# Second expert layer in blocks of 128 rows, with the sync engine loading rows, weights and bias

**Trace summary.** How to read it: one execution, slowest core, us unless ns; L and a number is a source line. 1 busy time by engine, 2 the same in 40 slices (tenths; PEclk the granted TensorE clock), 3 DMA queues, 4 the chain that set the end, 5 groups by cost and what they waited for, 6 DMA issues and landing times. The chain is left out here.

```text
span 2117.7 us, 32558 instructions
## 1 busy us (share of the span) xinstructions
PE 1693.8 (80%) x10528; PEld 1326.7 (63%) x10528; DVE 1353.9 (64%) x3349; ACT 963.6 (45%) x1124; POOL 413.3 (20%) x439
## 2 busy tenths in 40 slices
PE   4589788998884786659999967983897895998485
PEld 2244455555553675659999956872555784998474
DVE  4644799999997434565666664447326445788355
ACT  2433899999991242333333313331332443655121
POOL 1000000000001445211333345661001001022234
PEclk9799999999995699879999988995996998999697
DMA  2887322222271125650000005542000001211232
GB/s 84 336 314 287 88 59 58 58 58 58 58 126 40 46 75 157 181 156 1 11 10 11 15 18 174 191 157 65 0 0 23 0 0 27 56 36 34 82 86 57
DMA packets 157312, 174.28 MB, mean 82 GB/s; under 512 B 72981, under 2 KB 136335, under 8 KB 153125
## 3 DMA queue, kind: packets, MB, share of 16 engines
q1 hardware_dynamic: 142845, 136.91, 22.7%
q0 software_dynamic: 13808, 33.86, 4.9%
q10 hardware_dynamic: 576, 2.52, 0.3%
HBM read 125.00 MB, written 50.91 MB: 83 GB/s over the span
## 5 line engine op out<-in xcount | busy, mean ns | idle before, releaser
L713 ACT ACTIVATE head_loop_step<-head_loop_scores,head_loop_bigd 128x1664 fp8e4<-128x1664 f32 x232 | 371.1, 1671 | 18.7 <-DVE head_loop_masked L736 17.1
L778 PE MATMUL psum<-head_loop_masked,head_loop_parts 128*102 128x512 fp8e4 (+1 forms) x1664 | 329.2, 350 | 52.4 <-DVE head_loop_masked L736 50.9
L778 PEld LDWEIGHTS psum<-head_loop_masked,head_loop_parts 128*102 128x102 bf16 x1664 | 185.3, 130 | 192.4 <-issue 97.4
L736 DVE TENSOR_TENSOR head_loop_masked<-head_loop_step,edge 128x416 uint32<-128x416 uint32 x416 | 225.3, 588 | 2.1 <-ACT head_loop_step L713 1.9
L755 DVE TENSOR_SCALAR head_loop_step<-head_loop_scores,head_loop_negd 128x1664 uint8<-128x1664 f32 x184 | 199.3, 1083 | 4.2 <-DMA head_loop_scores<-head_scores 4.2
L1186 ACT ACTIVATE cosine_probs<-psum 128x512 f32<-128x512 f32 x169 | 101.0, 598 | 208.9 <-PE psum L1347 207.7
L1370 PEld LDWEIGHTS psum<-g_x,cosine_masked 128*128 128x128 f32 x1352 | 174.4, 191 | 11.8 <-DVE cosine_masked L1220 3.9
L1347 PE MATMUL psum<-normed_t,g_qt 128*128 (+1 forms) x684 | 178.2, 384 | 3.8 <-DVEq L1213 3.8
L1370 PE MATMUL psum<-g_x,cosine_masked 128*128 128x129 f32 x1352 | 180.4, 276 | 0.2
L1220 DVE SCALAR_TENSOR_TENSOR cosine_masked<-edge,cosine_probs 128x512 f32<-128x512 f32 (+1 forms) x169 | 121.5, 719 | 80.9 <-ACT cosine_probs L1186 42.3
L1762 PE MATMUL psum<-g_hp,weighted_weights 128*128 128x129 f32 x1352 | 160.5, 279 | 7.4 <-DVE weighted_weights L1703 7.1
(11 more groups left out here) (438 smaller groups left out, 2817.0 us busy)
## 6 DMA issues: line engine op xcount, KB each, us to landing
normed<-in_adj SPq DMA_DIRECT2D x12, 1664.0 KB, 8.6
g_a<-in_adj SPq DMA_DIRECT2D x11, 1664.0 KB, 8.4
expert_slots<-zero SPq DMA_DIRECT2D x1, 14784.0 KB, 54.2
head_loop_scores<-head_scores SPq DMA_DIRECT2D x16, 832.0 KB
head_loop_parts<-head_parts SPq DMA_DIRECT2D x16, 663.0 KB, 7.6
f0m_w<-in_f_w SPq DMA_DIRECT2D x25, 257.0 KB, 2.8
head_parts<-g_xall SPq DMA_DIRECT2D x1, 5304.0 KB
edge<-in_adj SPq DMA_DIRECT2D x3, 1664.0 KB, 10.4
```

The source lines that it names most:

```text
L713: nc.scalar.activation(ST[:, step % RING, :].bitcast(FP8), SB[:, q, :], ACT.Sigmoid, bias=BD[:, j, h:h + 1], scale=BIG, saturate=False).th ...
L736: nc.vector.tensor_tensor(ME[:, slot, :].rearrange("p (t i) -> p t i", i=P).bitcast(U32), ST[:, step % RING, :].rearrange("p (t i) -> p t ...
L778: last = nc.tensor.matmul(K.PS[0:C, 4 * q + b, 0:n], XH[:, q, j, :], ME[:, masked_slot(q, j), at:at + n].bitcast(FP8), start=(j == 0), sto ...
```

**Starting point.**

| | before |
|---|---|
| time, median of 3 runs | 2114.41 us (2113.25 to 2118.12) |
| profiled execution, its own time | 2119.48 us |
| profiled execution, span | 2117.7 us |
| mean granted TensorE clock | 0.901 |
| PE busy | 1693.8 us (80%) |
| DVE busy | 1353.9 us (64%) |
| ACT busy | 963.6 us (45%) |
| POOL busy | 413.3 us (20%) |
| DMA | 174.28 MB in 157312 packets |

**Task.**

```python
gate_logits = xf @ Wg + bg                      # xf: 3327 x 128, 8 experts
top_w, top_i = jax.lax.top_k(gate_logits, 2)
top_w = jax.nn.softmax(top_w, axis=-1)
w_dense = jnp.sum(jax.nn.one_hot(top_i, E) * top_w[..., None], axis=1)
for e in range(E):
    h = jax.nn.gelu(xf @ W1[e] + b1[e], approximate=False)   # W1[e]: 128 x 512
    out = out + w_dense[:, e:e + 1] * (h @ W2[e] + b2[e])    # W2[e]: 512 x 128
```

**Change tried.** The second expert layer takes 59 blocks of 128 rows instead of 33 of 256. Rows, weights and bias lie in rings of eight; hidden rows, transposed rows and results in rings of four. The hidden activations use two sets of PSUM banks, the sums two banks. Weights are loaded by the sync engine from a row that it reads with a `value_load`; GpSimd only scatters, once a block. TensorE runs its first products one block and its transposes two blocks ahead. The loops of registers are unrolled. A row now carries five notes, so that share and target come from three VectorE operations; the slots are filled with a row that is out of bounds as a target, instead of zeros.

```diff
-SPARSE_BLOCKS = 33
-SENT = P + 4
-SLOTS1 = 8 * REGION + 8 * PAIR_BLOCK
+SPARSE_BLOCKS = (2 * T * P + 8 * (P - 1)) // P
+SENT = P + 5
+SLOTS1 = 8 * REGION + 8 * P
...
-                               fill=((D["slots1"].rearrange("(p k) d -> p (k d)", p=P).rearrange("p (a b) -> p a b", b=P),
-                                      K.ZERO[:].unsqueeze(1).to_broadcast([P, SLOTS1 // P * SENT // P, P])), emptied))
+                               fill=((D["slots1"].rearrange("(p k) d -> p k d", p=P),
+                                      K.FAR[:].unsqueeze(1).to_broadcast([P, SLOTS1 // P, SENT])), emptied))
...
-        BLOCK, NB = PAIR_BLOCK, SPARSE_BLOCKS
-        RING, A = 3, BLOCK // P
+        BLOCK, NB = P, SPARSE_BLOCKS
+        RING, IN = 4, 8
...
-                    if b + RING < NB:
-
-                        pool.wait_ge(summed, b + RING + 1)
-                        weights(b + RING)
-                    pool.wait_ge(y_ready, b + 2)
-                    for a in range(A):
-                        nc.gpsimd.indirect_dma_start(out=results, ...
+                    q = b % RING
+                    pool.wait_ge(y_ready, b + 1)
+                    nc.gpsimd.indirect_dma_start(out=results, ...
...
+                def load(b):
+                    q = b % IN
+                    base = sp.value_load(BASE_ROW[0:1, b:b + 1], min_val=0, max_val=SLOTS1 - BLOCK)
+                    sp.dma_start(XE[:, q, :], slots[bass.ds(base, BLOCK), :]).then_inc(in_x[q], 16)
+                    row = sp.value_load(WROW[0:1, b:b + 1], min_val=0, max_val=7 * P)
+                    sp.dma_start(WB[:, q, :], D[f"{name}_w"][bass.ds(row, P), :]).then_inc(in_w[q], 16)
+                    expert = sp.value_load(EXPERT[0:1, b:b + 1], min_val=0, max_val=7)
                     sp.dma_start(B2[:, q, :], D[f"{name}_b2"][bass.ds(expert, 1), :].rearrange("a d -> (a d)")
-                                 .partition_broadcast(P)).then_inc(in_b[q], 16)
...
+                                 .partition_broadcast(P)).then_inc(in_w[q], 16)
+
+                for b in range(NB):
+                    if b >= IN:
+
+                        sp.wait_ge(y_ready, b - IN + 1)
+                    load(b)
...
+                turn(0)
+                up(0)
+                turn(1)
+                for b in range(NB):
+                    if b + 1 < NB:
+                        up(b + 1)
+                    if b + 2 < NB:
+                        turn(b + 2)
+                    down(b)
...
+                    link(nc.vector.scalar_tensor_tensor(HERE[:, q, :], x[:, 0:1].to_broadcast([P, 2]), EXPERT_F[:, b:b + 1], x[:, 1:3],
+                                                        ALU.not_equal, ALU.mult))
+                    link(nc.vector.tensor_tensor(HERE[:, q, :], HERE[:, q, :], x[:, 3:5], ALU.add))
+                    nc.vector.tensor_copy(TO[:, q:q + 1], HERE[:, q, 1:2])
```

More of the change, by code:

```diff
@@ L991, in __init__ @@
         self.AT, self.ROW = sb("r_at", [P, 2, E], F32), sb("r_row", [P, 2, 2], F32)
-        self.KMAX = REGION // PAIR_BLOCK
+        self.KMAX = REGION // P
         self.STEP, self.MANY = sb("r_steps", [P, self.KMAX], F32), sb("r_many", [P, E, self.KMAX], F32)
@@ L1003, in constants @@
     def constants(self, pool):
-        for dst, step, base, p in ((self.STEP, PAIR_BLOCK, 0, 0), (self.BI, 1, 0, 0), (self.PART, 1, 0, 1),
+        for dst, step, base, p in ((self.STEP, P, 0, 0), (self.BI, 1, 0, 0), (self.PART, 1, 0, 1),
                                    (self.BASE, REGION, -1, 0)):
@@ L1007, in constants @@
                                 allow_small_or_imprecise_dtypes=True).then_inc(self.consts, 1)
-        self.nc.gpsimd.iota(self.SENT[:, :, P], pattern=[[-P, T]], base=NP, channel_multiplier=-1,
+        self.nc.gpsimd.iota(self.SENT[:, :, P + 4], pattern=[[P, T]], base=0, channel_multiplier=1,
                             allow_small_or_imprecise_dtypes=True).then_inc(self.consts, 1)
+        self.nc.gpsimd.memset(self.SENT[:, :, P + 2], float(NP)).then_inc(self.consts, 1)
     def stats(self, v, link, base, i, added):
@@ L1079, in shares @@
         link(nc.vector.reciprocal(self.DEN[:], self.DEN[:]), base)
-        notes = self.SENT[:, bass.ds(2 * i, 2), P + 1:SENT]
+        notes = self.SENT[:, bass.ds(2 * i, 2), P:SENT]
         nc.vector.tensor_copy(notes[:, :, 0], self.FIRST[:, 0, :])
-        nc.vector.tensor_copy(notes[:, :, 1], self.DEN[:])
-        link(nc.vector.tensor_tensor(notes[:, :, 2], self.EXPD[:], self.DEN[:], ALU.mult), base)
+        nc.vector.tensor_copy(notes[:, :, 3], self.DEN[:])
+        link(nc.vector.scalar_tensor_tensor(notes[:, :, 1], self.EXPD[:], 1.0, self.DEN[:], ALU.subtract, ALU.mult), base)
     def tables(self, v, link):
@@ L1091, in tables @@
         link(nc.vector.tensor_tensor_scan(self.N8[:, 1, :], self.K.ONES[:, 0:E], self.N8[:, 0, :], 0.0, ALU.mult, ALU.add))
-        nc.vector.tensor_scalar(self.N8[:, 2, :], self.N8[:, 0, :], -float(PAIR_BLOCK), float(REGION), ALU.mult, ALU.add)
+        nc.vector.tensor_scalar(self.N8[:, 2, :], self.N8[:, 0, :], -float(P), float(REGION), ALU.mult, ALU.add)
         link(nc.vector.tensor_tensor(self.PAST[:], bcast_mid(self.N8[:, 1, :], NB), bcast_last(self.BI[:], E), ALU.is_le))
@@ L1100, in tables @@
         link(nc.vector.tensor_reduce(self.T33[:, 2, :], self.PAST[:, :, 0:E - 1], AX.X, ALU.add))
-        link(nc.vector.scalar_tensor_tensor(self.T33[:, 2, :], self.BI[:], float(PAIR_BLOCK), self.T33[:, 2, :], ALU.mult, ALU.add))
+        link(nc.vector.scalar_tensor_tensor(self.T33[:, 2, :], self.BI[:], float(P), self.T33[:, 2, :], ALU.mult, ALU.add))
         link(nc.vector.tensor_copy(self.BASE_ROW[:], self.T33[:, 2, :]))
@@ L1213, in _ @@
                 v.sem_inc(ready, 1)
-                v.wait_ge(router.consts, 5)
+                v.wait_ge(router.consts, 6)
                 def mask(c, g):
@@ L2373, in sparse_experts_stage, with hidden_at @@
     with ctx:
-        BLOCK, NB = PAIR_BLOCK, SPARSE_BLOCKS
-        RING, A = 3, BLOCK // P
+        BLOCK, NB = P, SPARSE_BLOCKS
+        RING, IN = 4, 8
         H = HT * P
-        XE = sb("rows", [P, RING, A, SENT], F32)
+        XE = sb("rows", [P, IN, SENT], F32)
         XET = sb("rows_t", [P, RING, BLOCK], F32)
-        WB = sb("w", [P, RING, 2 * H + HT], F32)
-        B2 = sb("b2", [P, RING, P], F32)
+        WB = sb("w", [P, IN, 2 * H + HT], F32)
+        B2 = sb("b2", [P, IN, P], F32)
         G = sb("hidden", [P, RING, HT, BLOCK], F32)
[L2382 to L2385, removed]
+        Y = sb("results", [P, RING, P], F32)
+        HERE, TO = sb("here", [P, RING, 2], F32), sb("to", [P, RING], I32)
+        in_x, in_w = [sem(f"in_x{q}") for q in range(IN)], [sem(f"in_w{q}") for q in range(IN)]
         transposed, xt_ready, hidden, active = sem("transposed"), sem("xt_ready"), sem("hidden"), sem("active")
         summed, y_ready, stored = sem("summed"), sem("y_ready"), [sem(f"stored{q}") for q in range(RING)]
-        held, dve = sem("held"), sem("dve")
+        dve = sem("dve")
         slots, results = D["slots1"], D["landing"]
-        TURNS = NB // RING
+        def hidden_at(b, h):
+            return K.PS[:, 2 + 2 * (b % 2) + h // 2, h % 2 * P:(h % 2 + 1) * P]
         with nc.Block(no_gpsimd_drain=True) as block:
@@ L2394, in _ @@
             def _(pool):
[L2395 to L2401, removed]
-                for b in range(NB):
-                    if b + RING < NB:
-                        pool.wait_ge(summed, b + RING + 1)
-                        weights(b + RING)
-                    pool.wait_ge(y_ready, b + 2)
-                    for a in range(A):
-                        nc.gpsimd.indirect_dma_start(out=results, out_offset=bass.IndirectOffsetOnAxis(ap=TO[:, b % RING, a:a + 1], axis=0),
-                                                     in_=Y[:, b % RING, a, :], in_offset=None, bounds_check=2 * NP - 1,
-                                                     oob_is_err=False).then_inc(stored[b % RING], 16)
+                for b in range(NB):
+                    q = b % RING
+                    pool.wait_ge(y_ready, b + 1)
+                    nc.gpsimd.indirect_dma_start(out=results, out_offset=bass.IndirectOffsetOnAxis(ap=TO[:, q:q + 1], axis=0),
+                                                 in_=Y[:, q, :], in_offset=None, bounds_check=2 * NP - 1,
+                                                 oob_is_err=False).then_inc(stored[q], 16)
@@ L2412, in _ @@
                 for q in range(RING):
-                    pool.wait_ge(stored[q], 32 * TURNS)
+                    pool.wait_ge(stored[q], 16 * len(range(q, NB, RING)))
             @block.sync
             def _(sp):
[L2417 to L2424, removed]
-                    sp.dma_start(B2[:, q, :], D[f"{name}_b2"][bass.ds(expert, 1), :].rearrange("a d -> (a d)")
-                                 .partition_broadcast(P)).then_inc(in_b[q], 16)
@@ L2428, in _ @@
[L2428 to L2435, removed]
+                def load(b):
```

(113 more changed lines are left out.)

**Forecast.** Sync engine bounds the second expert layer: 1274.24 plus 0.5, 59 x 3.42 = 202, about 8 and 2.6 us put the reload near 1485.5, 54 us longer. Forecast 2168 us, 2153 to 2183 in 8 of 10 cases.

**After the run.** The edit cost 2.4% of the run time.

| | before | after |
|---|---|---|
| time, median of 4 runs | 2116.26 us (2113.25 to 2122.41) | 2169.59 us (2165.26 to 2171.14) |
| ratio to before | | 1.0245, 95% interval 1.0216 to 1.0274 |
| profiled execution, its own time | 2119.48 us | 2170.61 us |
| profiled execution, span | 2117.7 us | 2168.9 us |
| first load of the stage to first reload of results | 1274.24 to 1431.20: 157.0 us | 1280.54 to 1489.51: 209.0 us |

The account below looks back on a forecast made before the run.

Parts of the forecast that it names:

- The limit: Second expert layer: the sync engine replaces TensorE as the limit, with three lookup-and-issue pairs needing about 3.42 us a block.
- The price of a pair: Sync engine's queue: one value load plus issue costs 1.13 us unhindered; three cost 3.40 us, about 3.42 with the wait.
- Rings of eight: Sync engine's loads: eight buffers only let the in-order queue run ahead, which it never does; other engines need under 3.42 us.
- The work of TensorE: Second expert layer: TensorE's work per block halves with 128 rows, to 1.98 us, or 117 us for 59 blocks.
- The sum: From the stage's first load to the first reload of results: reload near 1485.5 instead of 1431.2, so 54 us longer.
- the work behind the last issue: Stage end: bias landing, products, Gelus, VectorE operations and scatter take about 8 us, then 2.6 us to the first reload.
- The router's larger tables: Before the stage: tables growing from 33 to 59 columns put the first issue about 0.5 us later.
- The other side: Value loads overlap issues, sync engine under 2.3 us a block: transfers bind at 2.27 us, kernel about 2103 us; no chance of its own.
- The moved work: Outside the expert stage: the fill of the slots and the other router edits lie off the path; no time given.
- The clock: TensorE, half idle, could get a lower clock; at half speed it needs about the sync engine's time, adding a few us.

**Why the prediction was right.**

**The limit.** The prediction said that the limit of the second expert layer moves from TensorE to the sync engine, because that engine now has three pairs of a lookup and an issue for every block of 128 rows. That is the main cause of the measured slowdown from 2116.3 to 2169.6 us. In the changed kernel these pairs stand 1.10 us apart, 3.37 us a block on average; the sync engine waits 0.3 us in the whole stage for a free buffer (60.0 us before the change), and TensorE idles 68.8 us for the last load of a block. With the bias's lookup taken away (a fixed row instead) and nothing else changed, the kernel took 2137.1 us; with the lookups of weights and bias both taken away, 2102.6 us; with the weights gathered by GpSimd as before the change, and the bias waited for by VectorE instead of TensorE, 2130.3 us. In all three the number of blocks and of bytes was that of the change. In the old kernel with its 33 blocks of 256 rows, the weights moved to the sync engine alone left the time where it was (2118.4 us, against 2117.5 for the kernel before).

**The price of a pair.** It took 1.13 us from the pairs at the head of the old stage, where nothing held them up, and 3.42 us a block with the wait. Measured: 1.10 us as a rule, 3.37 us on average. This is why the forecast was close: the number came from a place in the old trace where the new limit already ran free, though it limited nothing there. The Trainium skill, DMA: Bandwidth & Descriptors, section "Latency and other measured facts", puts the floor of a `tensor_load` at about 600 ns. This trace does not bear that out for the instruction alone, whose median is 270 ns; the whole stretch from one DMA issue's end to the next one's start takes 0.76 us.

**Rings of eight.** It said that they only let the sync engine run ahead and that it never would. The 0.3 us of wait for a free buffer bears that out. No run changed the depth of the rings.

**The work of TensorE.** It put TensorE at 1.98 us a block, half of what a block of 256 rows took. Measured were 55.04 / 84 x 3.37 = 2.21 us in the changed kernel, and 74.68 / 80 x 2.23 = 2.08 us with the lookups of weights and bias taken away. So a block of half the rows still takes 56% of TensorE's time for a whole one (2.21 of 3.95 us). This cost nothing here, since TensorE was not the limit.

**The sum.** It forecast 59 x 3.42 = 202 us from the first issue to the last, and measured were 1478.29 - 1280.54 = 197.8. Of the 4.2 us too many, 59 x 0.05 = 3.0 are the price of a block and the rest is one distance too many, since the last issue stands before the end of its block's time. For the work behind the last issue it gave 8 us up to the last scatter (measured 1486.88 - 1478.29 = 8.6) and 2.6 us from there to the first reload of results (measured 2.6). The router's larger tables cost 0.4 us (from the last product of the router to the first load 7.95 us instead of 7.54), forecast was 0.5. But these terms were added wrongly: 1274.24 + 0.5 + 201.8 + 8 + 2.6 is 1487.1, 56 us behind 1431.2, and not 1485.5, 54 us behind. Measured, the stage is longer by 52.0 us and the kernel by 53.3. The slip hid part of the 4.2 us, which is luck, but it does not decide the outcome: by its own terms the forecast would have been 2170 us.

**Where the new stage starts.** In the profiled executions it starts 6.3 us later than before, but 7.2 us of shift stood already where the fill of the slots is issued (882.00 instead of 874.84), and from the first reload of results to the end of the span 679.4 us went by against 686.5 before, which takes it back. In four other kernels that were run for comparison the stage starts at 1275.0 to 1277.9, in between; one of these kernels has the code of before in all but the load of the weights, and its stage starts at 1277.93. We take this for the scatter of single executions, and so compare the stage by its length.

**The other side.** It said that if the sync engine needed under 2.3 us a block, transfers would bind and the kernel would take about 2103 us. The kernel with the lookups of weights and bias taken away comes nearest to that case: 2.23 us a block, a DMA share of 0.98, 2102.6 us. The estimates of 723 KB a block and of 318 GB/s were good (325 GB/s x 2.23 us = 725 KB). That the time matches so well is partly luck: in most blocks the sync engine's own lookup and issues, 2.05 to 2.15 us, still set the pace. It waited only 1.1 us for a free buffer, and a few long issues made the rest.

**The moved work.** It held the fill of the slots to lie off the path. It does, though the fill took 105.2 us after the change and 54.2 before, which it had not foreseen; from the fill's issue to the first load of the expert stage 398.5 us went by, and 399.4 before.

**The clock.** It allowed for a lower TensorE clock, since the engine idles more, and said that at half speed TensorE would need about as long as the sync engine and add a few us. By its own numbers half speed is 2 x 1.98 = 3.96 us a block against 3.42, so over all 59 blocks it would have been some 32 us. It did not come to that. Granted were 0.98 in the middle of the stage at 55.04 busy us of 84, and 0.93 from 1276 to 1490 us. In the slices from 1360 to 1400 us, where 0.91 was granted, the sync engine's issues stand 1.10 us apart as elsewhere, so nothing was lost there.

**What to carry to other kernels.**

A load whose address is looked up by the issuing engine holds that engine's queue more than twice as long as a plain issue (here 1.10 to 1.19 us against 0.38 to 0.48), and in these kernels it did so for loads of 64 KB and of 514 KB alike; so before a block is halved, count lookups and issues per block on each issuing queue and hold the sum against the new block time. A deeper ring should not help a queue that is itself the limit; no run tested it, but here the queue waited only 0.3 us for a free buffer. The same three loads were free at 4.37 us a block. At 59 blocks of 128 rows the lookups of weights and bias cost 67.0 us (2169.6 against 2102.6 us without them).

**What the runs showed of the hardware.**

The fill of the slots, 14364 KB written to DRAM from a constant in SBUF, took twice as long after the change, though it writes slightly less. Before, it wrote packets of 512 bytes, after, one packet of 532 bytes for a row. The DMA issues (KB, us to landing), first before, then after:

```profile
expert_slots<-zero SPq DMA_DIRECT2D x1, 14784.0 KB, 54.2
```

```profile
expert_slots<-far SPq DMA_DIRECT2D x1, 14364.0 KB, 105.2
```

And the busy times from 900 to 910 us, before and after (the last two columns are DMA share and GB/s):

```profile
900.00:910.00 10.00, 0.46 (x3) 0.06 (x1) 5.59 (x5) 6.86 (x6) 1.70 (x2) 0.76 1.00 290
```

```profile
900.00:910.00 10.00, 6.61 (x33) 5.30 (x31) 0.00 (x0) 5.52 (x10) 0.12 (x1) 1.00 1.27 149
```

The DMA engines are full both times and move 290 or 149 GB/s. (The share sums the times of packets, so it can exceed 1.) The trace of the kernel before shows the slow rate as well: its fill of the first layer's slots, also in packets of 532 bytes, moved 151 GB/s from 604 to 614 us. So the doubled time could have been read there in advance. Size and alignment of a packet changed together, so which of them costs the rate is open; no run separated them. It cost no time here: from the fill's issue to the first load of the expert stage 399.4 us went by before (874.84 to 1274.24) and 398.5 us after (882.00 to 1280.54), since the slots are first written by a scatter at 1023.5 us after the change, and the fill had landed by 987.2 us (882.00 + 105.2).
